# Graph network, layer 2: the groups of a batch weighed and summed in eight steps or in four

### What does this kernel compute?

```python
def _L2_gnn_ref(features, edge_index, weight_l, weight_r, att, bias):
    src, tgt = (edge_index[0], edge_index[1])
    h_l = (features @ weight_l).reshape(num_nodes, HEADS, OUT_F)     # 4 heads of 32
    h_r = (features @ weight_r).reshape(num_nodes, HEADS, OUT_F)
    x_i, x_j = h_l[tgt], h_r[src]
    e = jnp.sum(jax.nn.leaky_relu(x_i + x_j, 0.2) * att, axis=-1)
    seg_max = jax.ops.segment_max(e, tgt, num_segments=num_nodes)
    exp_e = jnp.exp(e - seg_max[tgt])
    seg_sum = jax.ops.segment_sum(exp_e, tgt, num_segments=num_nodes)
    alpha = exp_e / jnp.clip(seg_sum[tgt], 1e-16)
    out = jax.ops.segment_sum(x_j * alpha[..., None], tgt, num_segments=num_nodes)
    return out.reshape(num_nodes, HEADS * OUT_F) + bias
...
h = jnp.maximum(_layernorm(x, axis=-1), 0.0)
x = x + _L2_gnn_ref(h, edge_index, L2_gnn_weight_l, L2_gnn_weight_r, L2_gnn_att, L2_gnn_bias)
h = jnp.maximum(_layernorm(x, axis=-1), 0.0)
x = x + _L3_gnn_ref(h, edge_index, L3_gnn_W_gcn, L3_gnn_b_gcn, L3_gnn_W_ln)
```

### What was edited?

The groups of a batch are now weighed, summed and added two per step in four steps, and none in the four steps after. The first pair is handled in the step that handled the first group before; the eighth group comes four steps earlier than before. One-hots, weights, sums and additions keep their two buffers each. A group's sum now waits for an addition of its own step (that of the group two earlier), and a group's one-hot waits for a sum of the step before. The number of instructions on the data stays as it was, and so do the softmax, the blocks and the condition for gathering. VectorE reads 16 accumulator places per turn, as before, from another offset.

```diff
+        def pair_at(i, s, offset):
+
+            turn = (s - offset) % BATCH
+            if turn >= BATCH // 2:
+                return []
+            a = s - offset - turn + 2 * turn
+            return [a + k for k in range(2) if not isinstance(i, int) or 0 <= i * TURN + a + k < GROUPS]
...
 # VectorE
             def fused_step(i, s, starts):
-                if within(i, s, LAG):
-                    a, par = s - LAG, (s - LAG) % 2
-                    if within(i, s, LAG + 2):
+                for a in pair_at(i, s, LAG):
+                    par = a % 2
+                    if within(i, a, 2):
                         dve.wait_ge(s_agg, i * TURN + (a - 1))
...
-                if within(i, s, LAG + 1):
-                    a = s - LAG - 1
+                for a in pair_at(i, s, LAG + 1):
                     dve.wait_ge(s_agg, i * TURN + (a + 1))
-                    if within(i, s, LAG + 2):
+                    if within(i, a, 1):
                         dve.wait_ge(s_aad, i * TURN + a)
-                    w = ACC[:, bass.ds(starts[s if not isinstance(i, int) or i > 0 else a], P)]
+                    w = ACC[:, bass.ds(starts[a + (12 if not isinstance(i, int) or i > 0 else 0)], P)]
...
-                        return group_starts(mybir.EngineType.DVE, i * TURN - (LAG + 1), TURN)
+                        return group_starts(mybir.EngineType.DVE, i * TURN - 12, TURN)
...
-                    return group_starts(mybir.EngineType.DVE, max(0, i * TURN - (LAG + 1)), 2 if i == 0 else LAG + 1)
+                    return group_starts(mybir.EngineType.DVE, max(0, i * TURN - 12), 4 if i == 0 else 12)
...
 # TensorE
-                if within(i, s, LAG):
-                    a = s - LAG
+                for a in pair_at(i, s, LAG):
                     pe.wait_ge(s_ohg, i * TURN + (a + 1))
                     pe.wait_ge(s_wgt, i * TURN + (a + 1))
-                    if within(i, s, LAG + 2):
+                    if within(i, a, 2):
                         pe.wait_ge(s_aad, i * TURN + (a - 1))
                     for k in range(GT):
```

### What did one profiled run look like?

How to read it: one execution, slowest core, us unless ns; L and a number is a source line. 1 busy time by engine, 2 the same in 40 slices (tenths; PEclk the granted TensorE clock), 3 DMA queues, 4 the chain that set the end, 5 groups by cost and what they waited for, 6 DMA issues and landing times.

```text
span 3323.2 us, 65395 instructions
## 1 busy us (share of the span) xinstructions
PE 2728.9 (82%) x18199; PEld 2297.1 (69%) x18200; DVE 1747.0 (53%) x3862; ACT 1217.5 (37%) x2860; POOL 2225.1 (67%) x2209
## 2 busy tenths in 40 slices
PE   6878787888887869999877888788887888589996
PEld 2667676676676747988666666666666666579885
DVE  6666666666666654333414566665665655632113
ACT  2433333333333342000444455544555545320003
POOL 3677777777777717777117777777777777177771
PEclk8898999989889878999878888888988888789998
DMA  5454555555545527777134444444444444177772
GB/s 141 126 148 148 153 150 149 147 153 152 148 147 153 153 67 200 216 206 204 36 105 131 115 115 119 118 116 114 122 121 115 116 116 118 32 201 214 207 205 75
DMA packets 429341, 462.74 MB, mean 139 GB/s; under 512 B 53100, under 2 KB 357446, under 8 KB 429254
## 3 DMA queue, kind: packets, MB, share of 16 engines
q1 hardware_dynamic: 347478, 262.74, 27.9%
q0 software_dynamic: 69888, 143.27, 17.4%
q10 hardware_dynamic: 11888, 55.64, 4.4%
HBM read 385.80 MB, written 75.65 MB: 139 GB/s over the span
## 4 chain that ended last, share of the span: by engine, by line
PE 14%; POOL 14%; issue 10%; DMA 5%; DVE 4%; ACT 3%; DVEq 1%; ACTq 0%; POOLq 0%; SPq 0%
POOL HT L913 7%; POOL G L869 6%; PE PS L2462 3%; PE PS L2503 3%; PE PS L2465 3%; DMA G<-table,IDX 2%; DMA HT<-table,IDX 2%; POOL G L913 2%; PE PS L2473 1%; PE PS L2352 1%; ACT MSG L1198 1%; DVEq L509 0%; DVE OH L1947 0%; DMA table<-G 0%; ACT L1213 0%
## 5 line engine op out<-in xcount | busy, mean ns | idle before, releaser
L848 POOL DMA_INDIRECT G<-table,IDX x832 | 846.6, 1017 | 290.5 <-issue 264.5
L913 POOL DMA_INDIRECT HT<-table,IDX x624 | 629.8, 1009 | 232.4 <-issue 199.6
L869 POOL DMA_INDIRECT G<-table,IDX x520 | 522.8, 1005 | 293.7 <-issue 278.7
L2218 PE MATMUL PS<-EL 128*128 128x196 bf16 x2176 | 430.9, 361 | 114.8 <-DVE EL L1709 114.8
L2186 PE MATMUL PS<-OH,MSG 128*128 128x128 f32 x1664 | 374.7, 311 | 97.6 <-issue 50.1
L2293 PE MATMUL PS<-HT,EL 128*128 128x256 bf16 x1666 | 454.6, 273 | 0.1
L2294 PE MATMUL PS<-HT,H 128*128 128x256 bf16 x1666 | 454.7, 273 | 0.0
L2295 PE MATMUL PS<-HT,H 128*128 128x256 bf16 x1666 | 454.7, 273 | 0.0
L2218 PEld LDWEIGHTS PS<-EL 128*128 x2176 | 298.9, 145 | 203.6 <-issue 172.3
L1066 ACT CAST HT<-PS 128x392 bf16<-128x392 f32 x544 | 264.5, 486 | 454.4 <-PE PS L2218 453.9
L2186 PEld LDWEIGHTS PS<-OH,MSG 128*128 128x128 f32 x1664 | 296.3, 221 | 135.6 <-issue 120.3
(11 more groups left out here) (246 smaller groups left out, 4649.7 us busy)
## 6 DMA issues: line engine op xcount, KB each, us to landing
HT<-counts SPq DMA_DIRECT2D x238, 448.0 KB
counts<-HT ACTq DMA_DIRECT2D x68, 784.0 KB
EA<-dst_line SPq DMA_DIRECT2D x208, 256.0 KB
EA<-in_edge_attr_dram SPq DMA_DIRECT2D x207, 256.0 KB
G<-table,IDX POOLq DMA_INDIRECT x1560
EA<-hl_table SPq DMA_DIRECT2D x208, 64.0 KB
table<-H SPq DMA_DIRECT2D x39, 256.0 KB
HT<-table,IDX POOLq DMA_INDIRECT x624
```

The source lines that it names most:

```text
L848: nc.gpsimd.indirect_dma_start(G[:, slot, :], None, (table[0], table[2])[n], bass.IndirectOffsetOnAxis(IDX[:, slot:slot + 1], 0)).then_inc ...
L869: nc.gpsimd.indirect_dma_start(G[:, slot, :], None, which, bass.IndirectOffsetOnAxis(IDX[:, slot:slot + 1], 0)).then_inc(s_gathb[q], 16)
L913: nc.gpsimd.indirect_dma_start(ring(s)[:, k, :], None, table[2], bass.IndirectOffsetOnAxis(IDX[:, at:at + 1], 0)).then_inc(s_gath[s % RING ...
L2218: last = nc.tensor.matmul(to, rows_here, KEY[:, pair % 4, :, 2 * w + k], start=k == 0, stop=k == 1)
```

### How long did it take before?

| what | value |
| --- | --- |
| time, median of 3 runs | 3306.83 us (3304.2 to 3307.48) |
| profiled execution, its own time | 3325.12 us |
| span of the profiled execution | 3323.2 us |
| TensorE / VectorE / ScalarE / GpSimd busy, whole span | 82% / 53% / 37% / 67% |
| layer 2's gathers (L913): first start, last start | 1708.6, 2843.8 us |
| their number; shortest, median, longest duration | 832; 938, 945, 1658 ns |
| layer 2's sums (L2503): first start, last start | 1806.0, 2891.6 us |
| from 1840 to 2400 us: gathers, GpSimd busy | 417, 421.12 us |
| from 1840 to 2400 us: TensorE, VectorE, ScalarE busy | 459.63, 335.94, 278.98 us |

### What did the forecast say?

The prediction took GpSimd's gathers to pace layer 2, at 5.37 us a step. About 28 us of waits and some 3 us at the loop's end gave 3306.8 - 31 = 3276 us, between 3260 and 3300.

### Did it help?

Run time went down by 0.66%.

The changed kernel takes 3284.08 us (median of 4 runs, 3278.25 to 3292.41) against 3307.15 us for the kernel before in the same comparison (3304.2 to 3311.73): a ratio of 0.9934, 95% interval 0.9917 to 0.9951. It is 23 us faster.

What follows compares the result with a forecast made beforehand.

Steps and rivals of the forecast that it cites:

- two terms: Layer 2's gather loop: about 28 us of GpSimd's waits for sums back, and some 3 us at the loop's end.
- The waits, by their cause: Layer 2, a batch's last group: VectorE's softmax work delays its one-hot and sum; the trace shows a 2.21 us GpSimd wait.
- The waits, by their size: GpSimd's waits for a ring slot, that is for a sum, in layer 2: 34.1 us, about 28 expected back.
- The 3 us at the end of the loop: Between last gather and last softmax: fewer groups of the second-to-last batch lie there, saving some 3 us.
- The longer chain of the pairs: Four paired steps: 5.8 us against GpSimd's 5.37, expected hidden; if not, 46 us more, 3353 us; slower by over 0.2%: 0.07.

### Why was the prediction right, and where its terms were off?

The forecast was 3276 us, between 3260 and 3300; measured were 3284 us against 3307 us before. The direction and the place held: GpSimd's gathers pace layer 2, and what they no longer lose is what the program gains. That the sum came so close is in part luck: its two terms foretold 31 us and brought 19, and the rest came from waits filed elsewhere and from shorter gathers, which it did not count.

**The main cause.** In profiles of both kernels the loop of layer 2's gathers went from 1135.3 to 1100.4 us. Of these 34.9 us, about 22 are gaps in which GpSimd waited (26.0 us beyond the ordinary 0.30 us before, 3.6 us after), and about 12 are gathers that run faster (838.1 us busy before, 826.2 after). A second pair of profiles had 23.4 and 2.1 us of gaps, and 834.9 and 827.9 us busy. The timed difference is smaller, 23 us, and 26 us in a second comparison. These terms account for the whole loop: 831 intervals of 1.249 us (an undisturbed gather of 0.944 us and the ordinary gap of 0.305) make 1038 us, and with one wait at the loop's start (19.0 us before, 18.3 after), the gaps, and what the gathers took beyond 0.944 us (52.7 and 40.8 us) the sums are 1135.6 and 1100.6 us.

**The waits, by their cause: right in part.** The prediction said that the last group of a batch, the eighth, was summed late because the softmax occupied VectorE just before. That is shown: with the softmax cut short and the old order kept, the gaps before the eighth group's slot went from 10.6 to 12.4 us to 0.2 us. They are about half of all the gaps; what made the sums late behind the other half (12.8 to 13.6 us) no run separates. The prediction named two remedies, sums that come earlier and softmax steps free of weighing, and counted on both together. For the gaps either is enough. With the pairs kept but each slot held back until an event that lay near its old release, the gaps were 4.7 us (the time was 3291.4 us, and the 6.5 us by which it exceeds the changed kernel's are not explained). With the pairs spread over eight steps, two of them inside the softmax's steps and the eighth group only one step earlier than in the kernel before, the gaps were 4.1 us (3273.4 us against 3305.9 us before).

**The waits, by their size: the mis-sized term.** The prediction took the 34.1 us that the view of waits puts down to sums as time that could be had, and expected 28 of them. Each of those 51 waits holds the 0.30 us that lie between any two gathers, so only 18.8 us were waiting, and 14.8 us in 44 waits remained in the same rows, of which 1.6 us are waiting. In place of 28 us the rows gave 19.3. Another 6 us of true waiting stood under "issue", mostly in gaps of 0.7 to 0.9 us that the view could put down to nothing; these went too, and the whole of the gaps, counted directly, gave the 22 us.

**The 3 us at the end of the loop: not there.** The last sum started 47.8 us after the last gather before and 47.2 us after it now. The groups of the second-to-last batch are out of the way, and the last batch's first sum started 30.0 us after the last gather instead of 32.5; but its eight sums then took 15.9 us from first start to last instead of 13.6, because its pairs wait for one another: TensorE waits 1.7 to 2.0 us for the addition before each of the last three pairs.

**The longer chain of the pairs: right.** The prediction put it at 5.8 us a step, longer than GpSimd's 5.37, and at no cost. In the trace the sums of a batch's successive pairs start mostly 5.4 to 6.1 us apart (67 of 78 times), and TensorE waits 80.3 us in all for the pairs' additions; yet GpSimd's gaps beyond 0.30 us come to 3.6 us in the whole loop.

**What the prediction missed.** It took the gathers' own duration as fixed. Three more multiplications per batch between SBUF operands, with no new waits of GpSimd (gaps 3.1 us), lengthened the gathers by 17 us and the loop by as much, and took the whole gain back (3308.8 us, ratio to the kernel before 1.0011). So when VectorE works between SBUF operands is a part of the pace, and the change moved that work. VectorE does the same work in all the other kernels, and about as many gathers began while an instruction with two SBUF inputs ran: 250 before, 256 in the changed kernel, 252 with a pair in every second step. But 179, 117 and 101 of them took over 1.0 us, since 48, 125 and 113 began in the first 0.06 or the last 0.13 us of such an instruction, where only 8, 2 and 4 were lengthened. Why the starts fall so in the new order is not shown, and nothing in the prediction aimed at it.

### What carries over to other kernels?

Where one engine's instruction issue sets the pace, count its gaps directly, as the time from one instruction's end to the next one's start less the gap that is always there, and its instructions' own durations beside them: a view of waits mixes ordinary gaps with waiting and leaves some waiting under "issue". Work of another engine that is off the path can still lengthen the pacing engine's instructions; here it did so by what was running at the moment when a gather began, so where such work lies, and whether its inputs are in SBUF or PSUM, counts as well as its length. A late release can sometimes be cured at either end, by releasing ahead of the work that delays it or by making that work shorter.

### What did the runs show of the hardware?

A gather on GpSimd takes longer when it begins while VectorE runs an instruction with two inputs in SBUF, and not when that instruction reads PSUM. In the kernel before, 250 of the 832 gathers began while an instruction of VectorE with two SBUF inputs of 128 columns or more ran: 179 took over 1.0 us, the mean was 1.151 us and the longest 1.66 us. In the changed kernel it is 117 of 256, with a mean of 1.089 us. The gathers that began beside no VectorE instruction, or beside any other than those named here, took 0.944 us and never over 0.96 us in these two profiles. The lengthened gathers ended 0.75 to 0.84 us after that VectorE instruction had ended, in all eight profiles, and a gather that had begun before the instruction was not lengthened (161 cases in the kernel before, at most 0.952 us). So each of them looks held until the instruction was over. An instruction with one SBUF input also did it: in the changed kernel 23 gathers began while one of the softmax's multiplications by a constant (0.36 to 0.42 us, 385 columns) ran, and 22 of them took over 1.0 us, up to 1.12 us.

The Trainium skill's page "SBUF — State Buffer", section "Who interferes with whom", states that a VectorE instruction with two SBUF inputs contends with a GpSimd instruction that reads SBUF; the trace agrees, with means of 1.151 and 0.944 us in the kernel before (a gather reads its indices, the tile IDX, from SBUF). The same section tells of a probe in which such a two-input operation did not stall DMAs issued from GpSimd. For these indirect gathers the measurement differs, up to 1.76 us for one gather, and decides.
